# Group variances by ScalarE's root and a Newton step, context rows spread a batch later, softmax outputs turned a pair later with four buffers

### Which function is being tuned?

```python
# layer 0: self attention with 16 heads of 16 dims, then cross attention, then a routed mixture of experts
attn = softmax(SCALE * einsum('binc,bjnc->bnij', q, k)); out = einsum('bnij,bjnc->binc', attn, v)
...
# layer 1: rwkv time mixing; y is normalised within each head (16 dims) ...
var = y.var(axis=-1, keepdims=True)
yn = (y - mean) / jnp.sqrt(var + EPS)
out = (yn * ln_w + ln_b) * g @ Wo.T
...
# ... then attention in a band of 128 on either side, with the context rows as values, then dense experts
probs = softmax(where(valid, scores, big_neg)); out = einsum('bhcij,bhcjd->bhcid', probs, v_c)
```

### What was edited?

In the attention function the first turn of a quad's output and its reciprocal, GpSimd's scaling and the turn back each come one head pair later in their engine's order; the outputs that wait to be stored have four buffers with a semaphore each in place of two. The copy of the context rows comes after the fourth pair of the second batch of two, not after the sixth pair of the first. In rwkv the reciprocal root of the 1024 channels' 64 group variances a partition was a power on GpSimd; now VectorE scales the variance, ScalarE takes its root, VectorE the reciprocal r, and GpSimd makes one Newton step, r (1.5 - 0.5 v r r). The power's constant shrinks to four columns.

```diff
@@ phase_core
-        o_norm = ph.sb("o_norm", [P, 2, S])
+        o_norm = ph.sb("o_norm", [P, 4, S])
...
-        stored = [ph.sem(f"stored{s}") for s in range(2)]
+        stored = [ph.sem(f"stored{s}") for s in range(4)]
...
-            for s in range(2):
-                sp.sem_inc(stored[s], 64)
...
-                                     o_norm[32 * c:32 * c + DH, j % 2]).then_inc(stored[j % 2], 16)
-            for s in range(2):
-                sp.wait_ge(stored[s], B * QUADS // 2 * 64 + 64)
+                                     o_norm[32 * c:32 * c + DH, j]).then_inc(stored[j], 16)
+            for j in range(QUADS):
+                sp.wait_ge(stored[j], B * 64)
...
             def turn_back(i, s, j):
                 n = i * (2 * QUADS) + (s * QUADS + j)
-                dve.wait_ge(stored[j % 2], (i * QUADS + s * QUADS // 2 + j // 2) * 64 + 64)
+                j = j % QUADS
+                if n >= QUADS:
+                    dve.wait_ge(stored[j], n // QUADS * 64)
                 dve.wait_ge(scaled, n + 1)
-                nc.vector.transpose(o_norm[:, j % 2], o_scaled[:, j % 2]).then_inc(o_ready, 1)
+                nc.vector.transpose(o_norm[:, j], o_scaled[:, j % 2]).then_inc(o_ready, 1)
...
-                    if p >= 2 or not first:
-                        (turn_back if p % 2 else turn_out)(i, s, p // 2 - 1)
+                    quad = (i * 2 + s) * QUADS + (p + 1) // 2 - 2
+                    if quad >= 0:
+                        (turn_out if p % 2 else turn_back)(i, s, (p + 1) // 2 - 2)
                 if last:
+                    turn_back(i, s, QUADS - 2)
                     turn_out(i, s, QUADS - 1)
...
-                    if p % 2 == 0 and (p or not first):
-                        norm(p // 2 - 1)
-                    if v_rows is not None and s == 0 and p == 5 and i + 1 < B // 2:
+                    if p % 2 and (p >= 3 or not first):
+                        norm((p - 3) // 2)
+                    if v_rows is not None and s == 1 and p == 3 and i + 1 < B // 2:
                         spread(i + 1)
@@ phase_rwkv
-        power = ph.sb("power", [P, TPB * H])
+        power = ph.sb("power", [P, TPB])
...
+        groot = ph.sb("groot", [P, TPB * H])
+        newton = ph.sb("newton", [P, TPB * H])
...
@@ VectorE
                     nc.vector.tensor_reduce(sqs[:], heads(sq[:]), axis=AX.X, op=ALU.add).then_inc(sqs_done, 1)
+                    dve.wait_ge(sqs_done, d + 1)
+                    nc.vector.tensor_scalar(gvar[:], sqs[:], 1.0 / DH, GN_EPS, ALU.mult, ALU.add).then_inc(gvar_done, 1)
+                if s == 4 and ok(d):
+                    dve.wait_ge(groot_done, d + 1)
+                    nc.vector.reciprocal(grstd[:], groot[:]).then_inc(grecip_done, 1)
...
-                    dve.wait_ge(gpow, 2 * d + 2)
+                    dve.wait_ge(grstd_done, d + 1)
@@ ScalarE
+                if s == 3 and ok(d):
+                    act.wait_ge(gvar_done, d + 1)
+                    nc.scalar.activation(groot[:], gvar[:], ACT.Sqrt).then_inc(groot_done, 1)
@@ GpSimd
-                if s == 3 and ok(d):
-                    pool.wait_ge(sqs_done, d + 1)
-                    nc.gpsimd.tensor_scalar(gvar[:], sqs[:], 1.0 / DH, GN_EPS, ALU.mult, ALU.add).then_inc(gpow, 1)
-                    pool.wait_ge(gpow, 2 * d + 1)
-                    if d:
-                        pool.wait_ge(yn_done, d)
-                    nc.gpsimd.tensor_tensor(grstd[:], gvar[:], power[:], ALU.pow).then_inc(gpow, 1)
+                if s == 4 and ok(d):
+                    pool.wait_ge(grecip_done, d + 1)
+                    nc.gpsimd.tensor_tensor(newton[:], grstd[:], grstd[:], ALU.mult).then_inc(newton_step, 1)
+                    pool.wait_ge(newton_step, 3 * d + 1)
+                    nc.gpsimd.tensor_tensor(newton[:], newton[:], gvar[:], ALU.mult).then_inc(newton_step, 1)
+                    pool.wait_ge(newton_step, 3 * d + 2)
+                    nc.gpsimd.tensor_scalar(newton[:], newton[:], -0.5, 1.5, ALU.mult, ALU.add).then_inc(newton_step, 1)
+                    pool.wait_ge(newton_step, 3 * d + 3)
+                    nc.gpsimd.tensor_tensor(grstd[:], grstd[:], newton[:], ALU.mult).then_inc(grstd_done, 1)
```

More of the change, by code:

```diff
@@ L1202, in phase_rwkv @@
         sqs_done = ph.sem("sqs_done")
-        gpow = ph.sem("gpow")
+        gvar_done = ph.sem("gvar_done")
+        groot_done = ph.sem("groot_done")
+        grecip_done = ph.sem("grecip_done")
+        newton_step = ph.sem("newton_step")
+        grstd_done = ph.sem("grstd_done")
         yn_done = ph.sem("yn_done")
@@ L1714, in scales @@
                 pool.wait_ge(pow_done, 2 * g + 1)
-                nc.gpsimd.tensor_tensor(rstd[:], rstd[:], power[:, 0:TPB], ALU.pow).then_inc(pow_done, 1)
+                nc.gpsimd.tensor_tensor(rstd[:], rstd[:], power[:], ALU.pow).then_inc(pow_done, 1)
                 pool.wait_ge(pow_done, 2 * g + 2)
```

### Where does the old version spend its time?

The page is one execution under the profiler, slowest core; times in us unless marked ns, Lnnn a source line. Parts: engine busy times, 40 slices in busy tenths (PEclk is TensorE's granted clock), DMA queues, the critical chain, the costliest instruction groups (busy, mean ns, idle before and its releaser), DMA issues. The chain is left out here.

```text
span 3479.9 us, 53757 instructions
## 1 busy us (share of the span) xinstructions
PE 2768.3 (80%) x19330; PEld 2035.3 (58%) x19330; DVE 1541.0 (44%) x2957; ACT 1174.4 (34%) x2919; POOL 1052.8 (30%) x1329
## 2 busy tenths in 40 slices
PE   8577755999999997949999992776762767675998
PEld 4344434777777775849999991444542545453444
DVE  3365654555555552440000003666651545454555
ACT  2366631555555551002222212232321555450000
POOL 5322222333444432211111105567554212120000
PEclk9799987999999998959999996888885888786999
DMA  7755535111111114664555445556444452525110
GB/s 250 154 111 109 110 113 160 46 38 43 44 43 43 40 40 136 219 202 165 181 184 183 182 143 127 112 122 136 109 93 88 78 94 54 94 65 189 37 54 30
DMA packets 251625, 384.95 MB, mean 111 GB/s; under 512 B 30520, under 2 KB 188736, under 8 KB 245280
## 3 DMA queue, kind: packets, MB, share of 16 engines
q1 hardware_dynamic: 225744, 339.40, 36.9%
q10 hardware_dynamic: 19200, 25.17, 2.0%
q0 software_dynamic: 6480, 17.70, 1.8%
HBM read 267.94 MB, written 114.23 MB: 110 GB/s over the span
## 5 line engine op out<-in xcount | busy, mean ns | idle before, releaser
L1089 POOL TENSOR_TENSOR cross_probs<-cross_probs,cross_rsum 128x1024 f32<-128x1024 f32 x128 | 242.3, 1893 | 480.7 <-DVE cross_rsum L1066 480.7
L1957 PEld LDWEIGHTS moe_hT_ps<-moe_xgT,moe_w 128*128 128x128 f32 x2272 | 267.2, 193 | 5.5 <-issue 2.0
L1957 PE MATMUL moe_hT_ps<-moe_xgT,moe_w 128*128 128x128 f32 x2272 | 267.8, 277 | 1.4 <-ACT moe_xgT L2002 1.4
L1968 PE MATMUL moe_y_ps<-moe_w,moe_hT 128*128 x1136 | 257.0, 379 | 0.6 <-DVE moe_y L2137 0.6
L2137 DVE COPY moe_y<-moe_y_ps 128x256 f32<-128x256 f32 x71 | 30.1, 424 | 493.8 <-PE moe_y_ps L1968 493.8
L1012 ACT ACTIVATE cross_probs<-cross_s_ps,cross_nmax 128x256 f32<-128x256 f32 x512 | 235.2, 474 | 3.6 <-DVE cross_nmax L1060 3.6
L2250 PE MATMUL ffn_y_ps<-ffn_w,ffn_xt 128*128 128x512 f32 x512 | 231.6, 607 | 2.6 <-issue 2.5
L1968 PEld LDWEIGHTS moe_y_ps<-moe_w,moe_hT 128*128 128x128 f32 x1136 | 210.3, 190 | 26.7 <-issue 1.0
L2010 ACT ACTIVATE moe_hT<-moe_hT_ps 128x512 f32<-128x512 f32 x142 | 84.8, 597 | 406.6 <-PE moe_hT_ps L1957 406.6
L2036 POOL DMA_INDIRECT moe_xg<-scratch_x,moe_source x71 | 67.4, 949 | 429.8 <-PE moe_xT_ps L1946 427.4
L1060 DVE TENSOR_REDUCE cross_nmax<-cross_s_ps 128x2 f32<-128x512 f32 x256 | 164.8, 685 | 56.0 <-PE cross_s_ps L941 56.0
(11 more groups left out here) (252 smaller groups left out, 5785.9 us busy)
## 6 DMA issues: line engine op xcount, KB each, us to landing
moe_w<-in_w_T SPq DMA_DIRECT2D x79, 1024.0 KB, 4.9
scratch_cross_T<-cross_o_sb SPq DMA_DIRECT2D x128, 128.0 KB, 1.8
post_o<-scratch_cross_T SPq DMA_DIRECT2D x8, 2048.0 KB, 10.4
scratch_qk_parts<-qkv_parts SPq DMA_DIRECT2D x32, 384.0 KB, 2.6
scratch_x<-post_xo ACTq DMA_DIRECT2D x24, 512.0 KB, 3.4
scratch_rwkv_parts<-rwkv_parts SPq DMA_DIRECT2D x64, 192.0 KB, 3.1
scratch_y_sorted<-moe_y SPq DMA_DIRECT2D x71, 128.0 KB, 1.7
scratch_v_pad<-qkv_vp SPq DMA_DIRECT2D x8, 1024.0 KB, 5.5
```

The source lines that it names most:

```text
L1089: nc.gpsimd.tensor_tensor(probs[:, p % 2], probs[:, p % 2], rsum[:, p % 2].unsqueeze(2).broadcast_to([P, 4, S]), ALU.mult)\
L1957: mm = nc.tensor.matmul(hT_ps[:, j % 2, c, f * P:(f + 1) * P], w1[:, j % W1_BUFS, k, (4 * c + f) * P:(4 * c + f + 1) * P], xgT[:, j % 2, k ...
L1968: mm = nc.tensor.matmul(y_ps[:, 0:D], hT[:, j % 2, f], w2[:, ds(e, 1), f].rearrange("p a n -> p (a n)"), start=(f == 0), stop=(f == NF - 1))
```

### How long did it take before?

| what | before |
|---|---|
| median of 3 runs | 3474.78 us (3470.72 to 3478.58) |
| the profiled execution | 3481.65 us, its span 3479.9 us |
| mean granted TensorE clock | 0.889 of full speed |
| busy share: PE, PEld, DVE, ACT, POOL | 80%, 58%, 44%, 34%, 30% |
| row maxima of the self attention, first and last start | 134.8 and 461.0 us |
| group variances' power in rwkv, first and last start | 2245.4 and 2605.7 us |
| row maxima of the window attention, first and last start | 2682.9 and 3095.9 us |

### Did it help?

New time over old: 0.9631, so faster.

| kernel | median, us | lowest to highest | ratio to before | 95% interval |
|---|---|---|---|---|
| before | 3472.75 | 3470.41 to 3478.58 | | |
| changed | 3346.39 | 3339.97 to 3349.09 | 0.9631 | 0.9612 to 0.965 |

The changed kernel takes 126.4 us less. The profiled execution took 3344.96 us, with a span of 3343.0 us and a mean granted TensorE clock of 0.907. The two profiled executions lie 136.7 us apart, 10 us more than the medians, since the one of before (3481.65 us) lay above its median; stretches read from the traces add up to the larger number.

What follows compares the result with a forecast made beforehand. VectorE was taken to pace the self stage, the context copy's stall and then TensorE the window, GpSimd's power to delay rwkv. Gains add: 60 + 80 + 45 = 185 us, giving 3290 us, range 3235 to 3365.

Steps and rivals of the forecast that it cites:

- The context copy in the window stage, 80 us forecast: Window stage: moving GpSimd's context-row copy six pairs on hides about 12 us of each mean 14.4 us stall, about 80 us.
- the 101.0 us: Window stage: GpSimd's copy of context rows stood this long for its load, counted over seven copies.
- TensorE bounds the rest: Window stage: beyond the copy's stall TensorE is the limit, so the later turn brings little.
- The power in rwkv, 45 us forecast: Rwkv stage: replacing GpSimd's 10.58 us power, which delays scales TensorE needs, gains 6 us a group, 45 us in all.
- 1.5 estimated: Rwkv stage: GpSimd time in us of the steps replacing the power, estimated by the 0.24 us variance step.
- The table loads, feared as the way to a slower kernel: Rwkv: 16 loads of 1.28 us hold TensorE's banks, rows still late, self stage gains nothing: about 3490 us; slower chance 0.04.
- The self stage, 60 us forecast: Self stage: VectorE sets the pace; later turn and four buffers gain 60 us of 113.6 us of waits.
- The 60.3 us: Self stage: VectorE's wait for ScalarE's copy before turning a quad; turning a pair later should hide most.
- The 53.3 us: Self stage: VectorE's wait until a store frees one of two output buffers; four buffers should remove it.

### Why was the prediction right in two stages and wrong in one?

The forecast was 185 us of gain in three terms; 126.4 us were measured, 137.8 us by the stretches of the traces, where the execution of before lay some 9 us above its median. The main cause of the gain is the move of the context rows' copy: with that copy alone put back the kernel took 3443.61 us in place of 3346.39, 97.2 us more. The main cause of the shortfall is the self stage, where 50.5 of the forecast 60 us did not come.

**The context copy in the window stage, 80 us forecast, 88 us measured: right in its main cause, and near in size partly by luck.** The copy of the context rows stood in GpSimd's order for its load, and every engine behind the row-maximum split stood with it. Moved six head pairs on, it stood 13.2 us in place of 108.9; put back, it stood 104.0 us again. The forecast spread the 101.0 us over seven copies; they were six waits of 14.4 to 19.2 us, and a seventh of 7.9 us came on top. It put down nothing for the buffers here and little for the turns, because TensorE bounds the rest. The row maxima of this stage took 413.0 us before, 358.5 us with the copy moved but the old turns and two output buffers, and 324.9 us with all of the change. So the move without the buffers was worth 54.5 us, and with two buffers VectorE stood 66.2 us for stores that the forecast had not counted in this stage. The later turn cost time here where it was tried by itself: with four buffers and the self stage's loads issued a quad earlier, the maxima took 332.0 us with the later turn and 311.8 us without it.

**The power in rwkv, 45 us forecast, 40 us measured: right in mechanism and nearly in size.** The power held GpSimd for 10.58 us a group, and the other norm's scales, which TensorE's transposes need, stood behind it. The four GpSimd steps that replaced it took 1.18 us together (1.5 estimated). With the old rwkv stage put back the kernel took 39.3 us more. TensorE's waits for the normalised rows fell by 39.8 us and those for the group-normalised y by 19.4 us; its waits for the gated product, which the forecast did not name, grew by 19.1 us, because GpSimd's gathers and the difference in front of that product became the next to end last. The table loads, feared as the way to a slower kernel, were 14 of 1283 ns (16 forecast). In a middle group the one for the root ended before a wait of 3.29 us for the variance, and behind the one for Gelu ScalarE still waited 0.15 us for the matmul.

**The self stage, 60 us forecast, 9.5 us measured: wrong.** The step that failed is that VectorE sets the pace there, so that hiding most of its 60.3 us of waiting for a copied output and all of its 53.3 us of waiting for a free buffer would bring 60 us.

- The 60.3 us were slack. A quad of heads that nothing disturbs took about 4.3 us before and after (median 4.32 and 4.30 us), with the wait or without it. The wait came back as one for scores: VectorE's waits for scores went from 10.9 to 112.1 us, and were still 73.9 us once the loads were issued earlier. With four buffers and early loads the kernel was 17 us faster with the turns in their old order (3294.08 us) than turned a pair later (3311.17 us), the self stage itself being the same within 2 us (276.4 and 278.2 us). VectorE was one link of a ring (scores, maxima, split, rows, scores) in which some engine has to stand.
- The 53.3 us were a limit, but a second one lay just behind. The next group's load is issued in pieces, each behind SyncE's wait for an earlier quad's output. Before, no wait of TensorE for these loads shows: VectorE's waits for stores came in the same stretch as the transfers and held TensorE back meanwhile. With four buffers TensorE stood 5.7 us for the load's last piece in six groups, 34.2 us in all. With each piece of the load issued a quad earlier the self maxima took 278.2 us in place of 316.7, and the kernel 35.2 us less; with old turns and two buffers the same early loads brought nothing (3379.09 against 3378.48 us). Load and stores share one queue, and the prediction looked only at the stores.

So of the change's parts the copy's move, the power's replacement and the four buffers hold the gain. In the change as it stands the buffers and the later turn were only put back together, for 32.1 us more; what each does was separated with the earlier loads, which the change does not have. There, with the old turns, four buffers in place of two took the kernel from 3379.09 to 3294.08 us, and the later turn then took it up to 3311.17 us. How the time of a quad could be cut, and which of TensorE, ScalarE and the links between them sets its 4.3 us, was not tried.

### What carries over to other kernels?

A wait on a busy engine is worth what the next limit leaves of it: before counting it, look for who would stand if it were gone, in the same stretch, and above all for a prefetch that until now arrived just in time. Where the time of one turn of the loop is the same with and without a wait, the wait is slack, however large its total. An engine that issues both stores and loads in program order holds the loads back behind the stores' own waits, so prefetches go ahead of such waits. Here that was worth 35 us, but only with the four buffers.

### What did the runs show of the hardware?

A stall here cost more than its own length. In the self stage of the changed kernel TensorE stood 6.11 us for a load, and its matmuls then ran at half speed for a while:

```profile
249.97 1.91 PE L399 MATMUL self_o_ps<-self_probs,self_v 128*32 128x256 f32 x13
...
256.00 1.07 PE L399 MATMUL self_o_ps<-self_probs,self_v 128*32 128x256 f32 x16
```

Thirteen matmuls took 1.91 us there and sixteen 1.07 us a quad later. The granted clock was 0.50 between 248.6 and 252.0 us and 1.00 between 256 and 260 us, the lower and the higher of the clock's two levels (1.2 and 2.4 GHz). The mean granted clock between 145 and 400 us was 0.93 in the changed kernel and 1.00 with the loads earlier. Taking away 29.9 us of waiting shortened the stage by 38.5 us; the lower clock behind each wait fits the rest, though no run separates it.

A store of 16 KB landed 1.4 us after its issue at the least and 15.8 us at the most in the self stage of the kernel before, where the groups' loads go through the same queue. The median was 8.0 us for the stores between 221 and 246 us, beside a load, and 1.5 us between 255 and 262 us, without one. The Trainium skill (DMA: Bandwidth & Descriptors, Queues, rings and completion order) says that on each DMA engine descriptors of one queue are consumed in ring order. The late landings beside a load fit that, but no run here tells it apart from sharing of the transfers' rate.

A power of 64 elements a partition took 10.58 us on GpSimd, one of 4 elements 1.04 to 1.05 us in the rwkv stage of the changed kernel, while a product of the same 64 elements took 0.32 us.

Each of the 14 table loads by which ScalarE switched between root and Gelu took 1283 ns, and the profile's rows show 0.1 us of idle time in all ahead of the seven for the root and as much ahead of the seven for Gelu. In a middle group the load for Gelu began 0.01 us after the function before it and the next function 0.16 us after the load, 0.15 us of that waiting for a matmul. The Trainium skill (ScalarE: Activation LUTs, What ACT_TABLE_LOAD costs) gives about 1283 ns and a drain of about 1380 ns more for every switch to a different set. The trace agrees with the first figure, and no gap of the second shows here.
